# Graph network, two layers: the aggregation's engines one batch apart, a prelude split between its stretches, and paired edge products

**Profiler page.** The page is one execution under the profiler, slowest core; times in us unless marked ns, Lnnn a source line. Parts: engine busy times, 40 slices in busy tenths (PEclk is TensorE's granted clock), DMA queues, the critical chain, the costliest instruction groups (busy, mean ns, idle before and its releaser), DMA issues. The chain is left out here.

```text
span 3798.4 us, 51796 instructions
## 1 busy us (share of the span) xinstructions
PE 3120.8 (82%) x13410; PEld 2454.8 (65%) x13410; DVE 2172.0 (57%) x4821; ACT 1686.5 (44%) x3858; POOL 1886.3 (50%) x1845
## 2 busy tenths in 40 slices
PE   2777777777777769959959999999999999659798
PEld 1666666666664568736437777777777777436565
DVE  6333333333334530046459999999999999653515
ACT  1433333333334212224236776666676766332323
POOL 2577777777773025411026666666666666130010
PEclk9777777777778879979969999999999999779899
DMA  5455555555551136652047777777777777300000
GB/s 139 120 146 144 140 146 146 140 144 146 143 141 39 35 107 222 209 178 87 15 134 214 218 219 218 217 215 226 217 219 218 220 215 221 121 24 1 8 18 34
DMA packets 341518, 547.28 MB, mean 144 GB/s; under 512 B 170239, under 2 KB 221700, under 8 KB 337622
## 3 DMA queue, kind: packets, MB, share of 16 engines
q0 software_dynamic: 113216, 348.74, 32.6%
q1 hardware_dynamic: 220801, 185.13, 17.2%
q10 hardware_dynamic: 7236, 10.35, 0.8%
HBM read 493.32 MB, written 51.90 MB: 144 GB/s over the span
## 5 line engine op out<-in xcount | busy, mean ns | idle before, releaser
L2751 POOL DMA_INDIRECT store<-kv_d,src_of x832 | 870.3, 1046 | 416.1 <-issue 242.3
L802 POOL DMA_INDIRECT agg_rows<-xn_d,src_of x832 | 798.6, 960 | 294.6 <-issue 233.2
L827 ACT ACTIVATE agg_rows<-agg_rows,weight_of 128x256 f32<-128x256 f32 x832 | 368.8, 499 | 618.8 <-DMA agg_rows<-xn_d,src_of 617.5
L972 PE MATMUL agg_sums<-agg_rows,agg_member 128*128 128x257 f32 x1664 | 494.5, 462 | 86.1 <-DVE agg_member L903 78.6
L910 DVE TENSOR_TENSOR acc<-acc,agg_sums 128x257 f32 x416 | 176.3, 424 | 660.3 <-PE agg_sums L972 599.5
L972 PEld LDWEIGHTS agg_sums<-agg_rows,agg_member 128*128 128x128 f32 x1664 | 385.5, 238 | 177.5 <-DVE acc L910 105.5
L2775 PE MATMUL flash_query<-q,flash_mem_t 128*128 x1664 | 409.8, 390 | 49.3 <-DVE store L2980 37.7
L964 PE MATMUL agg_edge<-agg_we,agg_feats 65*128 65x32 f32 x1664 | 316.3, 366 | 138.8 <-DMA agg_feats<-in_ef_t_dram 138.8
L2788 PE MATMUL flash_sums<-store,flash_member 128*128 128x264 f32 x1664 | 423.4, 388 | 2.2 <-DVE store L3045 2.2
L964 PEld LDWEIGHTS agg_edge<-agg_we,agg_feats 65*128 65x128 f32 x1664 | 310.3, 292 | 158.3 <-DMA agg_feats<-in_ef_t_dram 158.0
L2775 PEld LDWEIGHTS flash_query<-q,flash_mem_t 128*128 128x128 f32 x1664 | 311.8, 192 | 100.4 <-issue 55.5
(11 more groups left out here) (466 smaller groups left out, 4536.7 us busy)
## 6 DMA issues: line engine op xcount, KB each, us to landing
moe_w<-in_L_ffn_W_dram SPq DMA_DIRECT2D x64, 512.0 KB
agg_feats<-in_ef_t_dram SPq DMA_DIRECT2D x52, 512.0 KB, 6.8
flash_goal<-goal_d SPq DMA_DIRECT2D x52, 512.0 KB, 4.4
agg_rows<-xn_d,src_of POOLq DMA_INDIRECT x832, 2.8
ep_d<-agg_ep SPq DMA_DIRECT2D x52, 256.0 KB, 3.2
store<-kv_d,src_of POOLq DMA_INDIRECT x832, 4.4
flash_ep<-ep_d SPq DMA_DIRECT2D x416, 32.0 KB
flash_flags<-flags_d SPq DMA_DIRECT2D x416, 32.0 KB
```

The lines of the kernel that those rows point to most:

```text
L802: pool.indirect_dma_start(rows[:, q, 0:D], None, sh.xn_d, bass.IndirectOffsetOnAxis(ap=sh.src_of[:, c:c + 1], axis=0)).then_inc(gathered[u ...
L827: act.activation(rows[:, q, 0:D], rows[:, q, 0:D], ACT.Copy, scale=sh.weight_of[:, bass.ds((UI * i + u) * SUBS + k, 1)]).then_inc(weighted, 1)
L972: last = pe.matmul(sums[:, u % 4, 0:W], member[:, u % WI * SUBS + k, :], rows[:, q, :], start=(k == 0), stop=(k == SUBS - 1))
L2751: pool.indirect_dma_start(ring[:, s, :], None, sh.kv_d, bass.IndirectOffsetOnAxis(ap=sh.src_of[:, c:c + 1], axis=0)).then_inc(gathered[p][ ...
```

**Starting point.**

| what | before |
|---|---|
| time, median of 3 | 3800.39 us |
| the profiled execution's own time | 3800.12 us |
| its span | 3798.4 us |
| TensorE matmul busy | 3120.8 us (82%), 13410 instructions |
| VectorE busy | 2172.0 us (57%) |
| ScalarE busy | 1686.5 us (44%) |
| GpSimd busy | 1886.3 us (50%) |
| indirect gathers of the aggregation (L802) | 832, 960 ns each |
| edge products (L964) | 1664 matmul instructions, 366 ns each |

**Computes.**

```python
xn = _layernorm(x, axis=-1)
# _L0_gnn_ref, with edge_vals = edge_weight and n_norm = deg ** -0.5
msgs = edge_vals[:, None] * x[edge_src]
agg = segment_sum(msgs, edge_dst, num_segments=N)
y = agg + eps_weight * x
h = relu(_batchnorm(y @ w1.T, gamma1, beta1))
y = relu(_batchnorm((h @ w2.T) * n_norm, gamma_h, beta_h)) + x
# _L0_mix_ref, on the same normed nodes
k = softmax(k, axis=2)                      # over the nodes
context = einsum('bhld,bhle->bhde', k, v)
out = einsum('bhde,bhld->bhle', context, q) # then @ W_out + b_out
# _L1_gnn_ref, second layer
ep = ef @ We + be
scores = einsum('ehd,ehd->eh', q[dst], k[src] + ep[:, None, :]) * scale
```

**Patch.**

1. The prelude no longer stands ahead of the items. Its pieces stand between stretches of them (a unit is 16 items; 26 units in all): the keys after unit 2, softmax sum and context after 5, `c0` after 8, the flags at 10 and 13.
2. TensorE makes the edge products, and VectorE the membership matrices, of the batch of four items that comes next, before it sums or adds the present one; VectorE reads four tile numbers at once.
3. The edge features of two halves lie one over the other on 128 partitions, and a block-diagonal 128x64 weight makes both products in one matmul. Each unit's features load as eight DMAs of 128 KB where it was two of 512 KB, two buffers in turn. The bias `be` leaves this product and is added to the key bias in `stage_mid`.
4. The attention's output (`xn @ c0 + b_out`) is added to `x` in five groups of five tiles between the last stretches of items, no longer in `stage_gnn0`. `eps * xn` starts the sum `acc` where it was zeroed.
5. In `stage_gnn0` the weights are loaded earlier, turning is interleaved with the first product, the norm rows are made between and in the second product and copied by VectorE, and four banks turn the result back where two did.

```diff
+    BI = 4
+    NBAT = NI // BI
+    HE = WS * DH // 2
     W = D + 1
...
-        feats = sb("feats", [ED + 1, WE])
-        we_s = sb("we", [ED + 1, DH])
+        feats = sb("feats", [P, 2, WE // 2])
+        we_s = sb("we", [P, 2 * DH])
...
+        KEYS_AT, ZSUM_AT, C0_AT = 2, 5, 8
+        FLAGS_AT, FLAGS_OUT_AT = (10, 13), (11, 14)
+        MIX_AT = (13, 15, 17, 19, 21, NI // UI)
+        MIX_TILES = NT // (len(MIX_AT) - 1)
...
+                def feats_load(n, p):
+                    for of, met in ((ef_t, unsorted == 0), (sh.ef_p, unsorted != 0)):
+                        with sp.If(met):
+                            for h in range(2):
+                                sp.dma_start(feats[h * ED:(h + 1) * ED, p, :], of[:, bass.ds(n * WE + h * (WE // 2), WE // 2)]
+                                             ).then_inc(feats_in[p], 16)
+
...
                 with sp.Fori(0, NW // 2 - 1) as i:
-                    for p in range(2):
-                        ep_store(2 * i + p, p)
-                        feats_load(2 * i + (p + 1))
+                    for n in range(2):
+                        for p in range(2):
+                            hold(sp, edge_ready, 4 * i + (2 * n + p + 1), sp_ticks)
+                            feats_load(4 * i + (2 * n + p + 2), p)
+                        ep_store(2 * i + n, n)
+                for p in range(2):
...
+                def items(first_i, end_i):
+                    for i in range(first_i, end_i):
+                        for u in range(UI):
+                            hold(act, gathered[u], 16 * SUBS * i + 16 * SUBS, act_ticks)
+                            for k in range(SUBS):
+                                q = u * SUBS + k
+                                act.activation(rows[:, q, 0:D], rows[:, q, 0:D], ACT.Copy,
+                                               scale=sh.weight_of[:, bass.ds((UI * i + u) * SUBS + k, 1)]
+                                               ).then_inc(weighted, 1)
+                            if u % BI == BI - 1:
+                                b = (UI * i + u) // BI
+                                n, p = b // 2 % 2, b % 2
+                                act.wait_ge(edge_ready, b + 1)
+                                act.wait_ge(ep_out[n], 16 * (b // 4) + 16)
+                                act.activation(ep[:, n, p * HE:(p + 1) * HE].rearrange("p (h c d) -> p h c d", h=2, d=DH),
+                                               edge[:, p, 0:HE].rearrange("p (c h d) -> p h c d", h=2, d=DH), ACT.Copy).then_inc(ep_ready, 1)
+
                 act.sem_inc(ep_out[0], 16)
...
-                act.sem_inc(ep_ready, 1)
+                items(0, KEYS_AT)
...
+                def members(b):
+                    for c in range(BI * b * SUBS, BI * (b + 1) * SUBS):
+                        dve.tensor_scalar(member[:, c % (2 * BI * SUBS), :], sh.lane[:, :], sh.lane_of[:, c:c + 1], None,
+                                          ALU.is_equal).then_inc(member_ready, 1)
+
+                def add_sums(b):
+                    _, tiles = nc.values_load_multi_w_load_instructions(
+                        sh.tile_id[0:1, BI * b:BI * (b + 1)], engines=(mybir.EngineType.DVE,), min_val=0, max_val=NT - 1)
+                    for n, t in enumerate(tiles):
+                        dve.wait_ge(summed, WI + BI * b + n + 1)
+                        a = sh.acc_rows[:, bass.ds(t, 1), 0:W].rearrange("p a w -> p (a w)")
+                        dve.tensor_tensor(a, a, sums[:, n, 0:W], ALU.add).then_inc(added, 1)
+                        dve.drain()
+
+                def items(first_i, end_i):
+                    for b in range(UI // BI * first_i, UI // BI * end_i):
+                        if b + 1 < NBAT:
+                            members(b + 1)
+                        add_sums(b)
...
+                dve.memset(k0_after[:, :], -2.0)
+                dve.drain().then_inc(keys_set, 1)
+                dve.memset(rows[:, :, D:W], 1.0)
+                dve.memset(sh.acc_rows[:, :, D:W], 0.0)
+                dve.drain().then_inc(loaded, 1)
+                dve.wait_ge(eps_in, 16)
+                dve.tensor_scalar(sh.acc_rows[:, :, 0:D], sh.xn[:, :, :], eps_s[:, 0:1], None, ALU.mult)
                 dve.memset(kt[:, N:NP], 0.0).then_inc(exp_ready, 1)
                 dve.memset(heads[:, :], 0.0)
+                dve.drain()
+                members(0)
+                items(0, KEYS_AT)
+
                 dve.wait_ge(keys_kept, len(COLS))
...
+
+                for n in range(len(MIX_AT) - 1):
+                    for t in range(MIX_TILES * n, MIX_TILES * (n + 1)):
+                        w = min(P, N - t * P)
+                        dve.wait_ge(mixed, t + 1)
+                        dve.tensor_tensor(sh.x[0:w, t, :], sh.x[0:w, t, :], keys[0:w, t % 2, 0:D], ALU.add
+                                          ).then_inc(mix_added, 1)
+                    items(MIX_AT[n], MIX_AT[n + 1])
...
+                def edges(b):
+                    p = b % 2
+                    pe.wait_ge(feats_in[p], 32 * (b // 2) + 32)
+                    if b >= 2:
+                        pe.wait_ge(ep_ready, b - 1)
+                    for c in range(WS // 4):
+                        last = pe.matmul(edge[:, p, 2 * c * DH:2 * (c + 1) * DH], feats[:, p, c * P:(c + 1) * P],
+                                         we_s[:, :], start=True, stop=True)
+                    last.then_inc(edge_ready, 1)
+
+                def sum_items(b):
+                    for j in range(BI * b, BI * (b + 1)):
+                        pe.wait_ge(added, j + 1)
+                        for c in range(j * SUBS, (j + 1) * SUBS):
+                            pe.wait_ge(weighted, c + 1)
+                            pe.wait_ge(member_ready, c + 1)
+                            last = pe.matmul(sums[:, j % 4, 0:W], member[:, c % (2 * BI * SUBS), :], rows[:, c % NB, :],
+                                             start=(c % SUBS == 0), stop=(c % SUBS == SUBS - 1))
+                        last.then_inc(summed, 1)
+
+                def items(first_i, end_i):
+                    for b in range(UI // BI * first_i, UI // BI * end_i):
+                        if b + 1 < NBAT:
+                            edges(b + 1)
+                        sum_items(b)
+
                 pe.sem_inc(summed, WI)
-                pe.wait_ge(mix_loaded, 64)
+                pe.wait_ge(loaded, 33)
+                edges(0)
+                items(0, KEYS_AT)
+
+                pe.wait_ge(mix_loaded, 80)
                 for g, (c, w) in enumerate(COLS):
...
-                pe.wait_ge(loaded, 33)
-                for i in range(0, NI // UI):
-                    for u in range(UI):
-                        if u % WI == 0:
-                            p = u // WI
-                            pe.wait_ge(feats_in, 32 * i + (16 * p + 16))
-                            pe.wait_ge(ep_ready, 2 * i + (p + 1))
-                            for c in range(WS):
-                                last = pe.matmul(edge[:, c * DH:(c + 1) * DH], feats[:, c * P:(c + 1) * P],
-                                                 we_s[:, :], start=True, stop=True)
-                            last.then_inc(edge_ready, 1)
-                        pe.wait_ge(added, UI * i + (u + 1))
-                        for k in range(SUBS):
-                            q = u * SUBS + k
-                            pe.wait_ge(weighted, NB * i + (q + 1))
-                            pe.wait_ge(member_ready, NB * i + (q + 1))
...
+                def turn(g):
+                    for t in tiles_of(g):
+                        if t >= 4:
+                            pe.wait_ge(turn_kept, t - 3)
+                        for k in range(KB):
+                            last = pe.transpose(row[:, t % 4, k * P:(k + 1) * P], sh.acc_rows[:, t, k * P:(k + 1) * P],
+                                                sh.ident[:, :])
+                        last.then_inc(turn_ready, 1)
+
+                def norms(g):
+                    c, w = COLS[g]
+                    for t in tiles_of(g):
+                        last = pe.matmul(row[:, g % 4, t * P - c:t * P - c + P],
                                          norm[:, t:t + 1].to_broadcast([P, P]), sh.ident[:, :], start=True, stop=True)
...
-                            if n == 0 and q < 4:
...
+
+                def product(n, g, of):
+                    c, w = COLS[g]
                     for m in range(KB):
                         q = KB * g + m
-                        if q < 4:
-                            pe.wait_ge(kept[1], KB * NG)
-                        else:
-                            pe.wait_ge(mix_added, q - 3)
+                        if q >= 4:
+                            pe.wait_ge(kept[n], q - 3)
                         for k in range(KB):
-                            last = pe.matmul(bank[:, q % 4, 0:w], sh.c0[:, k, m * P:(m + 1) * P],
```

(174 more changed lines are left out.)

152 lines of the change are left out of this document (66 added, 86 removed).

**Outcome.** The kernel now needs 1.8% less time.

The changed kernel took 3735.61 us (3730.37 to 3737.07, 8 runs) against 3802.14 us before (3799.91 to 3803.55, 8 runs). The ratio is 0.9824, with a 95% interval of 0.9813 to 0.9834. The medians lie 66.5 us apart; the profiled executions have spans of 3734.7 and 3798.4 us, 63.7 us apart.

What follows compares the result with a forecast made beforehand. The prediction took GpSimd's gathers to bound the aggregation and `stage_gnn0` to lie wholly on the path. From 3800 us it took 30 us off the aggregation and 33 us off `stage_gnn0`: 3737 us, 3716 to 3762 us 8 times in 10.

Steps and rivals of the forecast that it cites:

- GpSimd's gathers set the aggregation: Aggregation: GpSimd's 832 gathers, busy 798.6 us plus 233.2 us of own issue gaps, 1.24 us each, bound it; the change leaves them.
- the forecast's strongest rival: Aggregation: smaller feature loads or denser VectorE work slow each gather 0.1 us, 83 us, giving 3820 us; slower by over 0.2%: 0.04.
- The prelude held the ring full: Aggregation's start: GpSimd fills its 16-item ring while TensorE is in the prelude; items first takes 30 us off.
- Pieces shorter than the ring stay hidden: Aggregation: pieces between stretches that each hold TensorE less than the ring's 32 gathers, about 40 us, stay hidden.
- The front of `stage_gnn0`: Front loses constant's wait 6.3 us, degree 2.6, eps sums 12.7, norm rows 5.9; turning adds 9.8; net about 18 us off.
- the turning: Front of `stage_gnn0`: 9.8 us no longer hidden under VectorE's sums but in TensorE's order with the first product.
- The give-back: `stage_gnn0`: VectorE's copies of the norm rows and a colder TensorE at the stage's start give back about 3 us.
- The end of `stage_gnn0`: End loses the mix additions, 9.3 us busy and 10.5 us waiting: about 18 us after the first result's last ReLU.
- lightening an engine that waits for gathers: Aggregation: halved edge products, 316.3 us of TensorE busy time, free an engine that waits for gathers and bring nothing by themselves.

**Why the prediction was right, and where its terms were off.**

**The forecast** was 3737 us, 63 us off: 30 us from the aggregation and 33 us from `stage_gnn0`. Measured were 3735.61 us against 3802.14 us, and in the traces 63.7 us. The two main mechanisms were right, but that the sum fits so closely is luck: the aggregation gave 6.3 us less than forecast and `stage_gnn0` 7.6 us more.

**The main cause** is work taken off the serial stage behind the aggregation, plus a wait taken off GpSimd. `stage_gnn0` shrank from 115.2 to 74.6 us, and the stretch from first to last gather from 1077.6 to 1053.9 us. These two, 40.6 and 23.7 us, account for the whole difference of the traces within 1 us.

**GpSimd's gathers set the aggregation: right.** 832 gathers at 0.96 us with a gap of 0.30 us make 1.26 us each, before and after. The forecast had 1.24 us, since it counted only the 233.2 us of gaps that stand under GpSimd's own issue; the gaps under TensorE's name, save the one long wait, are the same 0.3 us each. The gathers did not slow either, 960 ns before and 962 ns after, where the forecast's strongest rival wanted 0.1 us more of each. With every edge product computed twice, 832 more matmul instructions, the gaps stayed 268.8 us and the kernel took 3732.0 us. The Trainium skill, "Perfetto Trace Analysis", section "DMA Instruction — SWDGE (GPSIMD)", says that the profiled end of such an instruction is the end of descriptor generation, not of the data's movement. The trace agrees: each takes GpSimd 0.96 us and its rows land 2.8 us after issue.

**The prelude held the ring full: right, its size too large.** With the whole prelude put back in front, GpSimd waited 34.9 us in one stretch and the kernel took 3765.9 us. The prediction took all 30.1 us that the waits list under TensorE. But 0.3 us of each of those 14 entries is the ordinary gap that follows any gather and is still paid after. Only 25.8 us of gaps went (294.6 to 268.8), and the gathers' busy time rose by 2.0 us, so 23.7 us was the gain.

**Pieces shorter than the ring stay hidden: right.** The ring holds 32 gathers, about 40 us. The softmax sum took TensorE away from the items for 17.7 us (287.5 to 305.2 us), and in the whole aggregation no wait of GpSimd on TensorE exceeds 0.3 us. Keys, softmax sum and context in one go behind unit 2, 43 us of TensorE, gave one wait of 9.3 us and 3742.7 us: moving brings most, splitting the rest.

**The front of `stage_gnn0`: right in kind, 18 us forecast, 22.8 measured.** The forecast took off 27.5 us (a constant's wait, the degree, the `eps * xn` sums, the norm rows) and put back 9.8 us for turning, which it took to hide under the sums before. TensorE's rows before, then after:

```profile
1189.84 5.92 PE L1069 MATMUL gnn_row<-ident,gnn_norm 128*128 128x128 f32 x50
...
1195.59 21.59 PE L1087 MATMUL gnn_bank<-gnn_yt,gnn_w 128*128 128x512 f32 x56
...
1221.90 23.33 PE L1087 MATMUL gnn_bank<-gnn_ht,gnn_w 128*128 128x512 f32 x56 [4.71 <-ACT gnn_ht L1138]
```

```profile
1141.51 3.53 PE L1138 MATMUL gnn_row<-ident,acc 128*128 128x128 f32 x16 [1.60 <-PEq L759]
1144.88 3.60 PE L1156 MATMUL gnn_bank<-gnn_yt,gnn_w 128*128 128x512 f32 x8
...
1165.77 4.43 PE L1156 MATMUL gnn_bank<-gnn_yt,gnn_w 128*128 128x512 f32 x16
1172.38 5.31 PE L1145 MATMUL gnn_row<-ident,gnn_norm 128*128 128x128 f32 x32 [2.19 <-DVE gnn_norm L1230]
1177.53 7.03 PE L1156 MATMUL gnn_bank<-gnn_ht,gnn_w 128*128 128x512 f32 x16
```

The stage starts at 1165.72 us before and at 1141.51 us after. Its first product started 29.9 us into it and now starts 3.4 us into it; interleaved with the turning the product takes 25.3 us where it took 21.6 us. The term that was mis-sized is the turning. It costs 7.1 us now (3.4 and 3.7), not 9.8 us, and 2.9 us of it stood bare before already, between the last sum's end at 1186.98 us and the norm rows at 1189.84 us. These two, 5.6 us, cover the miss. With the sums put back behind the degree and nothing else changed, the stage was 10.4 us longer, the degree's time on the path included: a piece took 4.2 us beside GpSimd's additions and 1.54 us alone, and the slow ones came first, where TensorE waited for them. The remaining 12.4 us (the wait for a constant, the norm rows, the interleaved turning) were not taken apart by a run.

**The give-back: about 3 us forecast, 3.2 us measured, mostly from another cause.** The forecast named VectorE's copies of the norm rows and a colder TensorE at the stage's start. But 2.6 of the 3.2 us lie ahead of the second product, which started 3.9 us after the first averages before and starts 6.5 us after them now. Between them stand the norm rows of the first four groups of columns, 5.31 us at a granted clock of 0.71. So these rows did not move wholly under other work. The rest of the stretch, with the copies (4.3 us busy) in it, is 0.6 us longer. The colder start lies in the front, and the 22.8 us are net of it.

**The end of `stage_gnn0`: 18 us forecast, 21.0 measured.** With the attention's output put back there, the stage was 19.0 us longer and its end, from the second averages on, took 31.8 us. In the kernel before it was 34.3 us, in the changed kernel 13.3 us. So the output is worth 18.5 us, as forecast, and the other 2.5 us had no term. In that run VectorE's last 25 additions took 8.4 us in a row, where before they took 9.5 us with 3.1 us of waiting for TensorE between them; against that, TensorE's product for the attention's output took 23.4 us and not 21.7 us. That the four banks for turning back, two before, made the additions denser was not shown by a run of its own. Placed behind the last item instead, the attention's output in its new form stood bare for 43 us. Its price between the items was nil: the last gather started at 1132.8 us with it there, at 1134.0 us with it moved out behind, and at 1133.3 us with none of it in the aggregation.

**What to carry to other kernels.**

When one engine feeds a stage at a fixed pace, place the other engines' serial work from before and after it inside it, in pieces shorter than the ring's depth in time. Here the gain came only from what kept the full ring waiting at the start or stood behind the last gather; lightening an engine that waits for gathers brought nothing. Before pricing a wait, subtract the gap that the engine pays anyway, and before using a mean duration look at its shortest and longest: a mean of two cases prices neither. Compare a forecast with the trace term by term: here errors of 6 and 8 us cancelled in the sum. For a change in one stage, compare stage ends in the trace, since identical code behind it moved by up to 9 us between kernels here.

**What the runs showed of the hardware that was not expected.**

- VectorE's two-input sums and GpSimd's additions, overlapping in time, slow each other: 1.54 to 4.18 us a piece and 2.88 to 4.14 us a piece. The Trainium skill, "SBUF — State Buffer", section "Who interferes with whom", has the rule: "A DVE instruction with two SBUF inputs contends with a GpSimd instruction that reads SBUF". The same section calls the ports that the two share an exclusive lock. The trace agrees nearly: 1.54 and 2.88 us in turn would make 4.42 us, an estimate, and the 4.18 and 4.14 us measured lie about 6% below it.
- A matmul from one partition that adds a bias row took 0.69 us a tile beside 1.13 us for the 256-deep product: 43 us bare for 25 tiles, 17.4 us of it TensorE's busy time on the bias row.
- With those 43 us of matmuls right behind the gathers, the kernel's runs split into two groups 38 us apart, with mean granted clocks of 0.879 to 0.883 and 0.870 to 0.874. The cause was not found: the upper group has no trace.
- In the 7.7 us ahead of `stage_gnn0` TensorE, busy for 4.1 of them, was granted 0.50 of its clock, the 1.2 GHz level; the first 16 turning instructions of the stage took 3.53 us, where later groups of 8 took 1.04 us. So the cold start costs about 1.5 us, an estimate (3.53 less twice 1.04), and the 29.5 us that follow the stage's start ran at 0.94.
